# Routing and experts in one block: shared PSUM, row words from ScalarE, unread matmuls and an early gelu table

**Profile.** The page is one execution under the profiler, slowest core; times in us unless marked ns, Lnnn a source line. Parts: engine busy times, 40 slices in busy tenths (PEclk is TensorE's granted clock), DMA queues, the critical chain, the costliest instruction groups (busy, mean ns, idle before and its releaser), DMA issues. The chain is left out here.

```text
span 616.6 us, 13716 instructions
## 1 busy us (share of the span) xinstructions
PE 483.4 (78%) x4367; PEld 363.9 (59%) x4429; DVE 400.4 (65%) x1228; ACT 301.6 (49%) x741; POOL 353.1 (57%) x429
## 2 busy tenths in 40 slices
PE   0969999987778878356766505999999999999960
PEld 0836767662445445245656405887888878887740
DVE  3523678997888887467878632666666666665640
ACT  0234576853689988557744203434443344433410
POOL 3509598873878878514677650355445554555541
PEclk9989999997799999878656655999999999999995
DMA  8834643220123221111142243232333233332225
GB/s 278 117 95 138 188 125 111 84 86 2 58 80 103 86 87 69 37 36 35 53 154 86 87 147 130 46 48 47 49 52 55 47 49 49 53 53 29 29 26 153
DMA packets 50613, 50.12 MB, mean 81 GB/s; under 512 B 21584, under 2 KB 40272, under 8 KB 50384
## 3 DMA queue, kind: packets, MB, share of 16 engines
q1 hardware_dynamic: 41168, 36.04, 19.9%
q0 software_dynamic: 7152, 9.36, 9.5%
q10 hardware_dynamic: 2224, 3.86, 1.8%
HBM read 36.46 MB, written 14.87 MB: 83 GB/s over the span
## 5 line engine op out<-in xcount | busy, mean ns | idle before, releaser
L1701 ACT ACTIVATE region<-ehp,aux 128x128 f32<-128x128 f32 x312 | 89.2, 368 | 118.7 <-PE ehp L1644 118.5
L1719 POOL CAST vaug<-region 128x512 bf16<-128x512 f32 x78 | 48.5, 622 | 114.1 <-ACT region L1701 114.1
L1644 PE MATMUL ehp<-aux,w1hi 128*128 128x128 bf16 x1248 | 112.3, 222 | 0.5 <-DVE aux L1754 0.5
L1644 PE MATMUL ehp<-aux,w1lo 128*128 128x128 bf16 x624 | 109.7, 219 | 0.0
L1644 PEld LDWEIGHTS ehp<-aux,w1hi 128*128 x1248 | 97.6, 97 | 5.3 <-DVE aux L1754 0.7
L1657 PE MATMUL eyp<-w2pair,vaug 128*128 x275 | 93.3, 379 | 0.0
L1660 PE MATMUL eyp<-w2pair,vaug 128*128 x312 | 78.7, 273 | 1.9
L1725 POOL DMA_INDIRECT y_sum<-aux x39 | 61.2, 1570 | 15.3 <-DMA y_sum<-aux 6.7
L1644 PEld LDWEIGHTS ehp<-aux,w1lo 128*128 x624 | 62.2, 100 | 0.0
L1769 DVE TENSOR_TENSOR aux<-eyp,wstage 128x256 f32<-128x256 f32 x39 | 16.6, 425 | 54.1 <-PE eyp L1657 53.1
L1761 DVE TENSOR_TENSOR vaug<-region,vaug 128x512 bf16<-128x512 f32 x78 | 50.6, 690 | 0.3 <-DVE aux L1748 0.2
(11 more groups left out here) (271 smaller groups left out, 1098.2 us busy)
## 6 DMA issues: line engine op xcount, KB each, us to landing
wstage<-in_wall SPq DMA_DIRECT2D x64, 256.0 KB, 2.6
aux<-row_buf SPq DMA_DIRECT2D x39, 129.5 KB, 2.1
x_all<-in_x SPq DMA_DIRECT2D x4, 512.0 KB, 9.0
w2pair<-in_ctxT ACTq DMA_DIRECT2D x2, 1024.0 KB, 12.5
vaug<-in_ctx SPq DMA_DIRECT2D x16, 128.0 KB, 3.7
aux<-in_ctxT SPq DMA_DIRECT2D x8, 256.0 KB
y_sum<-x_all SPq DMA_DIRECT2D x8, 256.0 KB
w2pair<-in_w1T SPq DMA_DIRECT2D x2, 512.0 KB, 5.0
```

The costliest lines, as they stand in the source:

```text
L1644: last = pe.matmul(hp[:, j % 2, f, :], w1(cc * NF + f, part), xT[:, j % 2, cc, xpart, :], start=(cc == 0 and n == 0), stop=(cc == NC - 1 a ...
L1701: last = act.activation(hf[:, j % 2, f * BLK:(f + 1) * BLK], hp[:, j % 2, f, :], ACT.Gelu, bias=b1T[:, bass.ds(e * NF + f, 1)])
L1719: pool.tensor_copy(hhi[:, j % 3, n], hf[:, j % 2, n]).then_inc(hi_done, 1)
```

**Old kernel.**

| | us |
|---|---|
| median of 3 timed runs | 614.49 (614.09 to 614.69) |
| the profiled execution | 618.31 |
| its span, first to last instruction | 616.6 |
| PE busy | 483.4 (78%) |
| DVE busy | 400.4 (65%) |
| POOL busy | 353.1 (57%) |
| ACT busy | 301.6 (49%) |
| TensorE's mean granted clock | 0.896 of full speed |

**Reference program.**

```python
x = x + _L1_xattn_ref(_layernorm(x), ctx, ctx)
x = x + _L1_ffn_ref(_layernorm(x), Wg, bg, W1, b1, W2, b2)

# _L1_ffn_ref
gate_logits = jnp.einsum('bsd,de->bse', x, Wg) + bg
gate_probs = jax.nn.softmax(gate_logits, axis=-1)
topk_probs, topk_idx = jax.lax.top_k(gate_probs, 2)
topk_probs = topk_probs / jnp.sum(topk_probs, axis=-1, keepdims=True)
onehot = jax.nn.one_hot(topk_idx, 8)
weights = jnp.einsum('bske,bsk->bse', onehot, topk_probs)
h = gelu(jnp.einsum('bsd,edf->bsef', x, W1) + b1)      # 256 -> 1024
y = jnp.einsum('bsef,efd->bsed', h, W2) + b2           # 1024 -> 256
return jnp.einsum('bsed,bse->bsd', y, weights)
```

**Change tried.** The two blocks become one, so that the barrier between them goes away; every engine goes on in its list and waits at semaphores instead:

- One PSUM tensor of 8 banks (`cps`) serves both halves. Experts take banks 0 to 3 (first product), 4 and 5 (second), 6 (transposes); bank 7 stays with the ranks.
- VectorE's last table step counts `end_ready` up to 2. SyncE waits for its tails, for `end_ready` 2 and for the four `moved`, and then reads the first rows. TensorE and ScalarE wait for `end_ready` 2. GpSimd no longer waits for `moved`.
- ScalarE's `row_words` takes the place of `ratios` and of GpSimd's copy: for every batch of a group one copy of two words and one exponential, straight into the packed rows. `meta` loses a row.
- Behind the last ranks TensorE makes 28 matmuls of 512 columns, then waits for the last `moved`, then 10 more; nobody reads their result (`keep_running`).
- Behind its tails ScalarE makes a gelu of one column (`warm`), which loads the table.
- Some names change (`xT` to `rowsT`, `tp_ready` to `rows_t_ready`, `low` to `low_half`).

The expert lists themselves are moved, not changed.

```diff
-            tp = c.enter_context(nc.psum_tensor("ctp", [P, NC, S], F32))
-            sps = c.enter_context(nc.psum_tensor("csp", [P, 512], F32))
...
+            banks = c.enter_context(nc.psum_tensor("cps", [P, 8, 512], F32))[:, :, :]
+            tp = banks[:, 0].rearrange("p (c t) -> p c t", c=NC)
+            sps = banks[:, 1]
...
+            tpp = banks[:, 6].bitcast(BF16)[:, 0:NC * 2 * BLK].rearrange("p (c a t) -> p c a t", c=NC, a=2)
+            hp = banks[:, 0:4].rearrange("p (u b) n -> p u (b n)", u=2).rearrange("p u (f t) -> p u f t", f=NF)
+            yp = banks[:, 4:6]
...
                     sp.wait_ge(zero_in, 16 * (E + 1))
+                    sp.wait_ge(end_ready, 2)
+                    for u in range(NPK):
+                        sp.wait_ge(moved[u], 16 * 2 * TB * (B // NPK))
...
+                    load_rows(0)
+                    load_rows(1)
+                    sp.dma_start(b2bc.rearrange("p e n -> p (e n)"), A["eb2"].partition_broadcast(P)).then_inc(b_in, 16)
+                    load_rows(2)
...
                             pool.wait_ge(ex_ready, g + 1)
-                            us = slice(u, u + TB)
-                            chain(pool.tensor_copy(packed_t[:, us, D:D + META], meta[:, :, tiles_of(b)].rearrange("p a n -> p n a")))
+                            pool.wait_ge(lo_ready, b + 1)
...
-                    for u in range(NPK):
-                        pool.wait_ge(moved[u], 16 * 2 * TB * (B // NPK))
+                    pool.wait_ge(x_out, 16 * (B + 1))
...
-                    def ratios(g):
+                    def row_words(g):
                         t0, n = GROUPS[g]
                         act.wait_ge(gap_ready, g + 1)
-                        act.activation(meta[:, 2, t0:t0 + n], gap[:, t0:t0 + n], ACT.Exp).then_inc(ex_ready, 1)
+                        if g == 0:
+                            act.wait_ge(made, 2)
+                        for b in range(t0 // TB, (t0 + n) // TB):
+                            rows = packed_t[:, TB * (b % NPK):TB * (b % NPK) + TB]
+                            act.activation(rows[:, :, D:D + 2], meta[:, :, tiles_of(b)].rearrange("p a n -> p n a"), ACT.Copy)
+                            last = act.activation(rows[:, :, D + 2], gap[:, tiles_of(b)], ACT.Exp)
+                        last.then_inc(ex_ready, 1)
...
                     clear_tails(act, range(1, E, 2))
+                    act.activation(warm, bg[:, 0:1], ACT.Gelu)
+                    act.wait_ge(end_ready, 2)
...
+                    def keep_running(k):
+                        for _ in range(k):
+                            pe.matmul(banks[:, 0], identb[:, :], w1hi[:, 0, 0:512], start=True, stop=True)
...
+                    pe.wait_ge(eq_ready, B)
+                    keep_running(28)
+                    pe.wait_ge(moved[(B - 1) % NPK], 16 * 2 * TB * (B // NPK))
+                    keep_running(10)
+                    pe.wait_ge(end_ready, 2)
...
-                    chain(dve.tensor_scalar(row_at, st, float(E * RS), None, ALU.min))
+                    dve.tensor_scalar(row_at, st, float(E * RS), None, ALU.min).then_inc(end_ready, 1)
+                    dve.wait_ge(end_ready, 2)
```

More of the change, by code:

```diff
@@ L1084, in program @@
             zero_at = space.cut(P, E, dt=I32)
+            warm = space.cut(P, 1)
             packed = space.cut(P, NPK, TB, PW // 2)
@@ L1098, in program @@
             m1, m2, gap = (space.cut(P, NT) for _ in range(3))
-            meta = space.cut(P, META, NT)
+            meta = space.cut(P, META - 1, NT)
             Cb = space.cut(P, NT, E, dt=BF16)
@@ L1395, in _, with transposes @@
                             logits(j - 1)
+                    pe.wait_ge(eq_ready, B)
[3 more added lines that the diff above has]
+                    pe.wait_ge(end_ready, 2)
+                    def transposes(j):
+                        pe.wait_ge(x_in[j % NX], 16 * (j // NX) + 16)
+                        if j:
+                            pe.wait_ge(rows_ready, j)
+                        for cc in range(NC):
+                            for part in range(2):
+                                c0 = part * D + cc * P
+                                last = pe.transpose(tpp[:, cc, part, :], xg[:, j % NX, c0:c0 + P], identb[:, :])
+                        last.then_inc(rows_t_ready, 1)
@@ new lines, in _, with held @@
+                    W1_LAST = 2 * (P - 1)
+                    w1_at = [[(w1hi_at, w1lo_at)[part] + W1_LAST + 2 * P * k for part in range(2)] for k in range(NC * NF)]
+                    w2_first = [w2_at + 4 * D * f for f in range(NF)]
+                    W1_ROW, W2_ROW = 2 * NC * FE, 4 * NF * D
+                    w1_reg, w2_reg, next_w2 = {}, None, None
+                    def held(reg, e, step, at):
+                        pe.reg_alu(reg, e * step, at, ALU.add)
+                        return pe.snap(reg, donate=True, min_val=at, max_val=at + (E - 1) * step,
+                                       guaranteed_mod_val=at % 256, out_of_modulus=256)
@@ new lines, in w1_addresses, with w2_addresses, w1 @@
+                    def w1_addresses(j, e, k):
+                        for part in range(2):
+                            w1_reg[k, part] = held(pe.alloc_register(f"w1_{j}_{k}_{part}"), e, W1_ROW, w1_at[k][part])
+                    def w2_addresses(i, e):
+                        return [held(pe.alloc_register(f"w2_{i}_{f}"), e, W2_ROW, w2_first[f]) for f in range(NF)]
+                    def w1(k, part):
+                        base = (w1hi_at, w1lo_at)[part] + W1_LAST
+                        return w1_bytes[part][:, bass.ds(w1_reg[k, part] - base, 2 * P)].bitcast(BF16)
@@ new lines, in _ @@
+                    e = {}
+                    transposes(0)
+                    e[0] = expert(0)
+                    for k in range(NC * NF):
+                        w1_addresses(0, e[0], k)
+                    transposes(1)
+                    for j in range(NBLK + 2):
+                        if j < NBLK:
+                            first_product(j)
+                        if j + 2 < NBLK:
+                            transposes(j + 2)
+                        for f in range(NF):
+                            if j >= 2:
+                                second_step(j - 2, f, w2_reg[f])
+                            if f == 0 and j + 1 < NBLK:
+                                e[j + 1] = expert(j + 1)
+                            if f == 2 and 1 <= j <= NBLK:
+                                next_w2 = w2_addresses(j - 1, e.pop(j - 1))
+                            if f >= 3 and f <= 6 and j + 1 < NBLK:
+                                for k in range(4 * (f - 3), 4 * (f - 3) + 4):
+                                    w1_addresses(j + 1, e[j + 1], k)
+                        w2_reg = next_w2
@@ L1779, in _ @@
                         if 1 <= j <= NBLK:
-                            low(j - 1)
+                            low_half(j - 1)
                         if j + 2 < NBLK:
```

291 lines of the change are left out of this document (111 added, 180 removed).

**Outcome.** Change in run time: -0.72%.

| | us |
|---|---|
| kernel before, median of 20 timed runs | 615.35 (613.8 to 617.01) |
| changed kernel, median of 20 timed runs | 611.15 (606.89 to 614.37) |
| ratio, 95% interval | 0.9928 (0.9913 to 0.9943) |
| the changed kernel's profiled execution; its span | 610.62; 608.9 |
| TensorE's mean granted clock in it | 0.908 |

The changed kernel is faster by 0.7%, some 4.3 us; by the interval it is 3.5 to 5.4 us. The prediction said 609.5 us with 607.6 to 614.4 as its range.

What follows compares the result with a forecast made beforehand. TensorE's expert blocks run almost without a hole, so only the third first-product's start could shift. Barrier 3.3, row words 0.6 and clock 1.0 us, said 5.0 with early copies, from 614.49 gave 609.5 us; range 607.6 to 614.4.

Steps and rivals of the forecast that it cites:

- The barrier: Between routing and expert blocks: SyncE waits for the scatters without GpSimd's drain, first row read 3.3 us earlier.
- The rule on taken branches: At SyncE's jump between blocks: an instruction fetch stall would add some 2 us of gain; the prediction left it out.
- The row words: GpSimd's queue before the last scatters: three copies of 0.19 us go away, 0.6 us together.
- The wait of 6 us: End of routing: VectorE's late read of the last ranks vanishes with matmuls queued behind, so tails land before the scatters.
- The other bound: For barrier plus row words if the wait stays and tails bind: 0.25 us, against the 3.9 us taken.
- Rival 1: The wait before the last ranks' read stays and the tails bind: 613.8 us, no change; chance 0.17.
- rival 4: Slower: SyncE's slow issuing moves from the tails onto the row reads, 617.2 us; chance 0.08.
- The unread matmuls and the clock: Start of the expert blocks: first product at or near the higher clock, gain 1.0 us, bounds 0 to 2.4.
- the third rows' landing: Start of the expert blocks: rows read behind the biases hold the second product, limiting the clock gain to 1.0 us.
- gelu's table: ScalarE's 1.28 us table load before the first gelus: covered before the third product, gain 0, at most 0.2 us.
- The ramp: Start of the expert blocks: first read at 369.1 us, first product near 373.4, third at 381.3.
- The prediction's doubt: The profiled execution was 3.8 us above the timed median, so some of its trace may be absent without the profiler.

Runs made afterwards that it cites:

- f1: The changed kernel, unedited, measured again: 609.92 us, ratio 0.9935 to the kernel before.
- f2: The changed kernel with GpSimd's drain put back behind the scatters, SyncE waiting for it: 613.09 us, ratio 0.9988 to the kernel before.
- h3: The changed kernel with row words back on GpSimd, no unread matmuls, no early table (one block and shared PSUM alone): 611.11 us, ratio 0.996 to the kernel before.
- h1: The kernel before, unedited, for a second profile: 612.56 us in one profiled run; its median beside it was 614.0 us.
- h2: The kernel before with one TensorE wait for VectorE's totals at the end of its first block: 612.83 us, ratio 0.9999 to the kernel before.
- e3: The kernel before, still two blocks, with ScalarE's row words, 28 unread matmuls and the early table: 613.03 us, ratio 0.9991 to the kernel before.
- e1: The changed kernel without its 28 and its 10 unread matmuls: 609.36 us, ratio 0.9927 to the kernel before.
- e2: The changed kernel with 1 unread matmul in place of 28 and none for the 10: 609.38 us, ratio 0.993 to the kernel before.
- e4: The changed kernel with the third and fourth row reads ahead of the 1 MB of biases, VectorE's bias wait moved: 609.12 us, ratio 0.9928 to the kernel before.
- i1: The changed kernel without unread matmuls and without the early gelu table: 610.55 us, ratio 0.9932 to the kernel before.
- f4: The changed kernel with third and fourth row reads ahead of the biases and 56 unread matmuls in one row: 609.05 us, ratio 0.9919 to the kernel before.
- f3: The changed kernel without unread matmuls, with one TensorE drain behind the last ranks: 609.87 us, ratio 0.9938 to the kernel before.

**Why the prediction was right, point by point.**

**The barrier, 3.3 us: right, and shown.** Putting back GpSimd's drain alone cost 3.2 us in timed runs (f1, f2), and the one block alone gained 2.5 (1.7 to 3.3) (h3). In the profiles S to Q falls from 5.5 (h1, h2, e3) to 2.3 or 2.8: 2.7 to 3.2 us. From the scatters' landing to the read it took 0.8 us, as predicted (365.65 to 366.46). The rule on taken branches that the prediction weighed stays unseen: The Trainium skill, "Runtime: NRT & Kernel Launch", section on instruction fetch mechanics, has a taken branch to a page outside the fetch window stall; in h1 the barrier lets SyncE go at 367.5 us, its register load behind it starts at 367.56, and the whole block end costs 0.4 us more than GpSimd's drain alone. Whether the code behind this jump lay inside that window, no run here shows. Of the 3.73 us between the first profiles of the two kernels, about 1 us had nothing to do with the change: there SyncE's tails were late and the scatters landed 2.4 us behind their issue's end, in h1 1.7.

**The row words, 0.6 us: right in the rows.** R to S is 12.82 to 12.84 us with GpSimd's copies (before, h1, h3) and 12.15 to 12.20 without (changed kernel, e1, e2, e3, e4, i1, f1, f2, f4). Only h2 (12.52) and f3 (12.03) lie outside. The timed runs can't size so little: h3 to i1 and e1 is 1.7 to 2 us by the ratios, with an uncertainty of 1.5, and e3 to the kernel before 0.6, with one of 0.9. The first is more than the rows give, and why is open. ScalarE's words delayed nobody at the last group: in the changed kernel they end at 351.8 us, and VectorE's slots at 353.3.

**The wait of 6 us: the number came, the reason was wrong.** The prediction said that this term decides, because the unread matmuls release the last ranks at once. The ranks are read at once with 28, with 1 and with none (e1, e2), behind a drain (f3), and in the kernel before itself (h1). The wait and the crawl of SyncE and ScalarE behind it stood in one execution of fourteen. What made them is open: I only know that neither the drain nor an empty queue is enough to make them. The step that failed is the one ahead of the sum: I took a stall that no row explained as a property of the kernel, and its end as something the change does. It did no harm, since in the runs without it GpSimd's path bounds the block (361.8 against 364.5 in h1), and that was the bound that I took. (The other bound should have read 0.30 us: 371.93 + 0.8 is 372.73.) Rival 1 (0.17) and rival 4 (0.08) were priced on that stall, and none of the thirteen other profiles gives them ground.

**The unread matmuls and the clock, 1.0 us: the size came in the profiles, by other steps; the timed runs neither show nor exclude it.** The clock rose earlier than I had it (356.4 us, not 363), fell during the pause, and the ten ran at the lower level in 4.45 us, as the bound said (4.3). Q to T is 11.88 and 12.21 us with them (changed kernel, f1) and 12.78 to 13.23 without (h3, e1, e2, f3, i1): about 1 us. The step that failed here is the reason for 1 us and not more: I had the third rows' landing hold the second product. It hardly did. In the kernel before, the register load of rows 9 (380.90) came 0.8 us behind that landing (380.13), and the forecast had them as one. Reading the rows earlier moved nothing (e4). Only in f1 does the sequencer's register load, at 372.86, stand right behind their landing (372.8), some 0.2 us later behind the start of the first product than in the changed kernel and e4. By the two chains, before to after: the first product 5.07 - 2.71 = 2.36 us; the ten matmuls end after the rows have landed and put the first product 0.54 us later behind the read (4.43 to 4.97); and from its end to the third product 0.51 us more (3.69 to 4.20), because TensorE is now ahead of its sequencer: the first product ends at 374.14, the register steps for the second at 374.64. That is 2.36 - 0.54 - 0.51 = 1.31. In the ratios of the timed runs nothing of it can be seen: with unread matmuls 0.9928, 0.9935 and 0.9928 (changed kernel, f1, e4), without them 0.9927, 0.993, 0.9938 and 0.9932 (e1, e2, f3, i1). But each has an interval of 0.9 to 1.4 us to either side, so a gain of 1 us could hide there. Without them product 1 took between 3.95 and 5.05 us, with 56 of them 5.04: at what level it runs is chance in part, and one profile of each can't give the mean. Of four profiles with the 28 and the ten, product 1 took 2.71 us in three and 4.32 in f2, where the rows came 3 us later. Whether the gain that three profiles show is there on average is open.

**gelu's table, 0: right.** i1 has 0.9932 and e1 0.9927, and in i1's profile the gelus are done 2.4 us before the product that needs them.

**The ramp.** Less the 2.2 us that had gone upstream, the prediction's marks were 366.9 (first read), 371.2 (first product) and 379.1 (third); they came at 366.46, 371.43 and 378.34. ScalarE's table load stood right behind its tails (358.39), as said. The third block's transposes waiting for their rows did not come.

**The sum.** 4.9 us were forecast, some 4.3 measured, and the interval of 3.5 to 5.4 us holds both; i1 has 4.2 by its ratio (0.68% of 614.92) with the first two terms alone, which were put at 3.9. If a term was too large, the clock term is the likeliest, but the runs can't tell. The median of 611.15 us lies above the 610.7 at which the forecast's own range ended, because the kernel before measured 615.35 us beside it and not 614.49; 0.9928 of 614.49 would be 610.1. The prediction's doubt, that its profile was 3.8 us above the median, was well placed, but the excess lay elsewhere: h1's last ranks begin at 349.96 instead of 353.63, so 3.7 us of it were spent upstream. From the third product to the end it is 229.7 to 230.6 us in all fourteen: the expert blocks are untouched, as claimed.

No kernel of the study is shown to be faster than the changed one. i1 measures the same with 38 matmuls, an early table load and their waits left out, and would be the one to keep.

**What to carry to other kernels.**

A drain on GpSimd at the end of a block can cost microseconds when its DMAs have already landed (2.69 us here, behind 32 indirect ones). If engines only need to know that the DMAs are done, let them wait at the DMAs' semaphores in one block, and check that the drain at the kernel's end, which then takes longer, is still covered. Before a stall that no row explains enters a sum, take a second profile of the same kernel: it costs one run. And where a change brings several parts, measure the plainest part alone, since helpers such as unread matmuls may add nothing that can be measured.

**What the runs showed of the hardware.**

- GpSimd's drain behind the 32 scatters took 2686 to 2688 ns in every kernel that has it (before, h1, h2, e3, f2), always with the scatters landed. The one at the kernel's end, behind 39 more indirect DMAs, took 3227 to 3231 ns in these five, and 5871 ns in the nine kernels in which it follows all 71. An estimate from these three: 0.083 to 0.084 us for each indirect DMA since the last drain. Whether it goes by DMAs or by their rows (128 in each), no run separates.
- TensorE's drain took 648 ns behind the last ranks (f3, h1; 5600 in the first profile of the kernel before), 13 ns where a wait stood ahead of it (h2) and 4090 ns behind 28 queued matmuls (e3).
- One execution can hold a stall of 5 us on TensorE and a slow stretch on SyncE and ScalarE that none of the thirteen other profiled executions had, a second one of the same kernel among them.
- A dense stretch does not secure the clock for what comes 4 us later: 10.87 us of unread matmuls at 2.4 GHz, then 4.60 us with 0.91 busy, then a first product of 5.04 us at 1.2 GHz (f4). In the changed kernel the fall came earlier, in the pause of 5.2 us; the ten unread matmuls behind it ran at 1.2 GHz, and the product behind them at 2.4.
- Untouched code ahead of the routing block ended between 248.25 and 252.10 us in fourteen profiles (the barrier's release of SyncE). That is nearly as much as the whole effect of the change, so spans of two profiles can't be subtracted without a common mark behind it.
